# A depthwise-convolution network on 8 cores: the corner copies of the pixel ring one step later in SyncE's order, and another column order of x1

## What was changed

Two edits. In SyncE's list the corners get the lag MOVE + 1 and stand first, so that step 2n+3 has the corners of pair n, then the load of `x_c` and the edges of pair n+1, and step 2n+4 the small taps of pair n+1. And x1, with all that is laid out like it (`y`, `y_small`, the totals), gets the column order (b, i, j): the copies out of PSUM write that order, the host prepares `x_own` in it, and a tile of the FFN is four neighbouring columns; `tile_columns` goes.

```diff
-        by_image = lambda t, j: t[:, 0:COLS].rearrange("p (q b) -> p q b", b=B)[:, j.start * RBLOCKS:j.stop * RBLOCKS]
-        image_first = lambda t, j: t.rearrange("p (b q) -> p q b", b=B)[:, j.start * RBLOCKS:j.stop * RBLOCKS]
+        by_image = lambda t, j: t[:, 0:COLS].rearrange("p (j i b) -> p b i j", i=RBLOCKS, b=B)[:, :, :, j]
+        image_first = lambda t, j: t.rearrange("p (b i j) -> p b i j", b=B, j=CBLOCKS)[:, :, :, j]
...
-            staggered(C, [(first_of_pair(load_next), MOVE), (first_of_pair(lambda n: edges_moved(sp, n)), MOVE), (end_of_pair(lambda n: corners_moved(sp, n)), MOVE), (load_rest, MOMENTS),
+            staggered(C, [(end_of_pair(lambda n: corners_moved(sp, n)), MOVE + 1), (first_of_pair(load_next), MOVE), (first_of_pair(lambda n: edges_moved(sp, n)), MOVE), (load_rest, MOMENTS),
                           (end_of_pair(load_next_small_taps), MOMENTS)])
...
             def centre(t):
-                cols = slice(tile_columns(t)[0], tile_columns(t)[-1] + 1, RBLOCKS)
+                cols = slice(t * TCOLS, (t + 1) * TCOLS)
...
-                                   rstd[:, tile_columns(t)[0]:tile_columns(t)[-1] + 1:RBLOCKS].unsqueeze(2).broadcast_to([PIX, TCOLS, C]),
+                                   rstd[:, t * TCOLS:(t + 1) * TCOLS].unsqueeze(2).broadcast_to([PIX, TCOLS, C]),
...
-                    mm = pe.transpose(back[:, p, k * PIX:(k + 1) * PIX], x1[:, :, tile_columns(t)[k]], ident[:])
+                    mm = pe.transpose(back[:, p, k * PIX:(k + 1) * PIX], x1[:, :, t * TCOLS + k], ident[:])
...
-        first = tiles[0:SLOTS].transpose(1, 5, 3, 0, 4, 2).reshape(C // X1_CHUNK, X1_CHUNK, PIX, SCOLS)
+        first = tiles[0:SLOTS].transpose(1, 5, 3, 0, 2, 4).reshape(C // X1_CHUNK, X1_CHUNK, PIX, SCOLS)
```

More of the change, by code:

```diff
@@ L875, in by_pixel @@
     return t.rearrange("c (r q) -> c r q", q=HW)
[L878 to L882, removed]
 def own_tile(t):
```

## What the kernel has to compute

```
x = x + BN(dwconv31x31(ln_c(x))) + BN(dwconv5x5(ln_c(x)))   # statistics over all 16 images
t = tokens(x);  t = t + quantised_ffn(ln_t(t))              # 96 -> 384 -> 96, in groups of 3 images
x = x + window_attention(ln_c(x))                           # 7 x 7 windows, 12 heads
t = tokens(x);  t = t + experts(ln_t(t))                    # 4 experts, 2 kept
```

## Baseline

| | |
|---|---|
| median of 3 runs | 1770.25 us (1765.22 to 1775.03) |
| the profiled execution | 1764.0 us |
| its span on the slowest core (core 3) | 1762.2 us |
| spans of the 8 cores | 1736.2 to 1762.2 us |
| statistics of ln_c | up to about 118 us |
| convolution | about 118 to 964 us |
| first FFN pass | about 966 to 1072 us |
| the rest (second pass, attention, experts) | to the end |

### One profiled run, no edit

The page is one execution under the profiler, slowest core; times in us unless marked ns, Lnnn a source line. Parts: engine busy times, 40 slices in busy tenths (PEclk is TensorE's granted clock), DMA queues, the critical chain, the costliest instruction groups (busy, mean ns, idle before and its releaser), DMA issues. The chain is left out here.

```text
span 1762.2 us, 33594 instructions; the slowest of 8 cores (1736.2 to 1762.2 us)
## 1 busy us (share of the span) xinstructions
PE 1506.2 (85%) x12114; PEld 992.1 (56%) x12114; DVE 1238.6 (70%) x2647; ACT 1088.7 (62%) x1643; POOL 492.4 (28%) x612
## 2 busy tenths in 40 slices
PE   5849799988989889988896787995889987699998
PEld 2327565666656656656664443552666665366665
DVE  6876454566656556656564787988899997488888
ACT  3545444546555555555563555994888887488886
POOL 4000211212121222212123992100455555111110
PEclk9989877889999999999998998997999999599999
DMA  9999888988888888988881000000000000011111
GB/s 244 243 223 208 176 185 183 211 197 203 196 215 186 203 213 186 220 197 196 205 205 34 1 1 1 1 1 1 3 2 3 2 3 3 15 49 54 56 53 56
DMA packets 77958, 204.01 MB, mean 116 GB/s; under 512 B 17204, under 2 KB 36344, under 8 KB 77618
## 3 DMA queue, kind: packets, MB, share of 16 engines
q1 hardware_dynamic: 49756, 106.37, 25.3%
q10 hardware_dynamic: 28038, 95.50, 23.8%
HBM read 169.38 MB, written 4.89 MB: 99 GB/s over the span
## 5 line engine op out<-in xcount | busy, mean ns | idle before, releaser
L538 PE MATMUL p_large<-tile_x,p_matrices 128*128 128x240 f16 (+5 forms) x1440 | 442.9, 308 | 13.5 <-DVE p_matrices L684 13.5
L539 PE MATMUL p_large<-tile_x,p_matrices 128*128 128x240 f16 (+5 forms) x1440 | 442.6, 307 | 0.0
L540 PE MATMUL p_large<-tile_x,p_matrices 128*128 128x240 f16 (+5 forms) x1440 | 441.2, 306 | 0.0
L692 DVE BATCH_NORM_STATS2 p_part<-p_y 128x6 f32<-128x448 f32 x96 | 60.3, 628 | 256.2 <-PE p_means L578 155.9
L511 POOL TENSOR_TENSOR x<-x,p_small_part 128x336 f32<-128x336 f32 x47 | 43.1, 917 | 648.9 <-ACT p_small_part L648 648.9
L538 PEld LDWEIGHTS p_large<-tile_x,p_matrices 128*128 128x128 f16 x1440 | 151.0, 105 | 74.7 <-ACT p_matrices L599 14.2
L599 ACT ACTIVATE p_matrices<-taps 128x1920 f16<-128x1920 f16 x96 | 172.4, 1796 | 16.6 <-issue 15.6
L621 ACT ACTIVATE p_y<-p_large 128x336 f32<-128x336 f32 x96 | 74.7, 778 | 171.9 <-PE p_large L540 171.9
L539 PEld LDWEIGHTS p_large<-tile_x,p_matrices 128*128 128x128 f16 x1440 | 145.8, 101 | 60.4 <-issue 6.2
L540 PEld LDWEIGHTS p_large<-tile_x,p_matrices 128*128 128x128 f16 x1440 | 145.8, 101 | 57.4 <-issue 7.1
L1797 POOL TENSOR_TENSOR a_p_lo<-a_p_f,a_p_hi 128x384 f16<-128x384 f32 x128 | 114.3, 914 | 120.5 <-ACT a_p_f L1648 119.7
(11 more groups left out here) (354 smaller groups left out, 4037.8 us busy)
## 6 DMA issues: line engine op xcount, KB each, us to landing
taps<-lines ACTq DMA_DIRECT2D x186, 480.0 KB, 6.8
x_c<-in_x_tile SPq DMA_DIRECT2D x48, 448.0 KB, 7.7
p_ring_x<-tile_x SPq DMA_DIRECT2D x192, 83.5 KB
m_gates<-gates SPq DMA_DIRECT2D x16, 588.0 KB, 4.5
p_x_in<-in_x_tile SPq DMA_DIRECT2D x20, 448.0 KB, 9.0
x<-in_x_own SPq DMA_DIRECT2D x12, 672.0 KB, 8.3
p_ring_x<-tile_x SPq DMA_DIRECT2D x96, 75.5 KB
p_x_in<-in_x_tile SPq DMA_DIRECT2D x20, 336.0 KB, 10.7
```

The costliest lines, as they stand in the source:

```text
L538: pe.matmul(out, t_hi, hi, start=first, stop=False)
L539: pe.matmul(out, t_hi, lo, start=False, stop=False)
L540: return pe.matmul(out, t_lo, hi, start=False, stop=last)
```

## A guess before measuring

SyncE's serial loop was taken to bound the convolution; 85 us there, after 12 us off for the clock, plus 8 us from the FFN tiles make 93 us: 1770.25 - 93 = 1677 us, range 1640 to 1740.

## On the chip

The edit saved 4.9% of the run time.

The changed kernel takes 1683.7 us (median of four runs) against 1769.1 us (the runs of the table above and one more), a ratio of 0.951 (95% interval 0.947 to 0.955), so it is 4.9% faster. The forecast was 1677 us with a range of 1640 to 1740. Of the runs of the changed kernel one took 1755 us with a lower clock on the cores of one die, and it is left out of the ratio.

The account below looks back on a forecast made before the run.

Parts of the forecast that it names:

- SyncE's serial loop sets the old pace: Convolution, SyncE's queue: a 17.0 us turn, waiting 5.8 us a pair for its own edge copies, sets the pace.
- Below 14.4 us it is no longer the loop that decides: SyncE will stand at the small taps and wait for TensorE: SyncE's queue: the turn falls to 10.7 us, so SyncE waits for TensorE about 4 us a pair.
- both signs: SyncE's queue: wait for edge copies falls from 273 us to under 50; a wait for TensorE of 150 us or more appears.
- The delay of the corners costs nothing: Convolution: corners of pair n wait for the end of pair n-2, with a slack of 7 to 10 us for TensorE.
- What is late next: DMA work of 14.8 us a pair, pairs at 15.3, bounds 14.4 and 15.9: Convolution: DMA engines set the next pace, 15.3 us a pair for 17.4, a gain of 97 us (69 to 138).
- The clock at 0.81 returns for 116 us and takes 12 us of it: Convolution, core 3: 6.8 pairs at the 0.81 clock stay at 17.1 us each, cutting the gain by 12 us.
- The FFN tiles give 8 us: FFN pass, GpSimd's `centre`: below 1.2 us without the jumps in reading; 42 tiles from 2.41 to 2.22 us, 8 us gained.
- The copies out of PSUM cost nothing either way: Convolution, ScalarE: the copies' new strides may make them faster or slower, but they lie off the path; costed at nothing.
- The other signs: Convolution: DMA share 0.95 or more, TensorE's wait for small taps under 10 us; if it waits for matrices, DMA is the bound.
- The lower bound of 1647 us: Whole kernel: the fast end of the forecast's own bounds, 1647 to 1713 us, which got a chance of 0.64.
- The rival in which the clock takes the gain back: Convolution: dense PE brings the 0.81 clock; 1727 us if for three quarters of the stage, 1748 if for all; chance 0.13.

Follow-up runs that it names:

- e1: The kernel before with only SyncE's new order, x1 in the old column order; ratio 0.955 to the kernel before.
- e7: The kernel before, but low halves of the taps loaded only to a quarter of each run (wrong products); ratio 0.953 to the kernel before.
- e9: The kernel before, but corners copied from tile_x in eight DMAs of two pixels, with no wait for the edges; ratio 0.977 to the kernel before.
- e5: The changed kernel, but low halves of the taps loaded only to a quarter of each run (wrong products); 1610.9 us, ratio 0.910 to the kernel before.
- e3: The changed kernel, but the corners of a pair stand behind the next pair's edges instead of ahead of them; ratio 0.977 to the kernel before.

## Looking back

### Why the prediction held, and where it did not

- *SyncE's serial loop sets the old pace.* Right. e1 shortens it by the order alone; e7 keeps it and stays at its pace with idle DMA engines. e9 takes its wait away and gains 2.3%, and no more, because four more issues a pair, and longer ones, stand in its place.
- *Below 14.4 us it is no longer the loop that decides: SyncE will stand at the small taps and wait for TensorE.* This step failed. It was worked out with the landing of the old kernel. SyncE's wait for its edges is 184 us and not under 50, and its wait at the small taps for TensorE 2 us and not 150. The edges land 8.0 us after their issue, 6.1 before, and the turn is 11.9 us of issues and 4.0 of waiting, still without a wait for anything else. e5 comes near both signs, 12 and 123 us, with the DMA engines at 0.82.
- *The delay of the corners costs nothing.* Not borne out as it stands. The slack of 7 to 10 us rested on a landing of 4 to 6.4 us and on a SyncE that keeps up. In the changed kernel the corners land 6.1 us after their issue in the mean and up to 12.7, and 46 of the 54 us that TensorE stops end with them. The trade pays all the same: e1 has the whole gain. One place further behind, most of it is gone (e3).
- *What is late next: DMA work of 14.8 us a pair, pairs at 15.3, bounds 14.4 and 15.9.* This is the term of the sum that was mis-sized. It measured 15.84 us, at the upper bound: the gain was 71 us for 97. The share did reach 0.97. The 14.8 came from a stretch that ends with pairs for which little is left to load; over pairs 1 to 42 the work was 15.0 us before and is 15.3 after (means of the cores).
- *The clock at 0.81 returns for 116 us and takes 12 us of it.* It did not return on any core in this execution, so nothing was taken, and the convolution gained 71 us where the sum had 85. Before, core 3 had it for 28 us more, from 191 to 219 us, which the prediction did not count.
- *The FFN tiles give 8 us.* Right in its mechanism, 13 us in size. `centre` fell to 0.87 us, near the lower bound, and GpSimd is no longer the bound. A tile went from 2.36 to 2.03 us, where the sum had 2.41 and 2.22; adding the durations of one engine's instructions gave too much for VectorE, as they overlap by a little.
- *The copies out of PSUM cost nothing either way.* Right (e1 against the whole change).
- *The other signs.* The DMA share came as said, and TensorE's wait for small taps is under 10 us. But what TensorE waits for in their place are the corners, and not the matrices.

The nearness of the forecast, 1677 us for 1683.7, is luck in part. The profiled executions differ by 79 us, 14 less than the 93 of the sum: 14 too much for the convolution, 5 too little for the tiles, and 4 us around them. That the medians differ by 85 us makes up 6 of these. The lower bound of 1647 us does not follow from its terms, which give 1643; nothing hangs on it.

The rival in which the clock takes the gain back did not come: e5 has PE busy throughout with a granted clock of 1.00. The peak-current rule of the Trainium skill's page "TensorE: Matmul & The Clock Gate" stands in its section "Seeing it yourself". It would have held dense cores like these at 0.81, and that stretch does not bear it out: from 146 to 800 us all eight cores have PE busy for 653 us or more of 654, at a clock of 1.00. In e9 two cores of one die did have 0.81 for 159 us.

### What to carry to other kernels

A queue that issues transfers and then waits for one of them has a pace of its own, issues plus landing; look at one turn of it and ask how long the inputs of its next step have been ready. Put the work that waits for something else into the landing, and do not count on the old landing: here it grew from 6.1 to 8.0 us as the engines filled. Taking a wait away by more issues can only change what the queue's time is spent on (e9). Tying all issues to the consumer's end lost time here, because the full engines fell behind and then ran dry when the consumer stopped (e3). Read the work of the next bound from a stretch in which its load is all there.

### What the runs showed of the hardware

The copies out of PSUM fell from 0.78 to 0.45 us for 336 elements, and stayed at 0.43 to 0.45 us for 112 (medians of L621 and L622). After the change both write to 112 places 16 bytes apart, three elements or one in each. Before, the 336 elements went to 336 places. So the time goes with the places written, by an estimate from these figures 1.5 ns each, not with the elements; reading PSUM 112 columns apart costs nothing that shows. By the Trainium skill, page "SBUF — State Buffer", section "Door 1: The DMA port swizzle", SBUF pays per new line of 16 bytes; for these copies of ScalarE the trace agrees. For GpSimd's `centre` it agrees for what is read and not for what is written: the written operand still jumps 384 bytes with each element, and `centre` (0.87 us) is within 5% of `scale` (0.83 us), which has no jump. The two operands that are read, 28 bytes apart before and neighbours now, were the price.
